# The head of a chunked fast-weight scan: later fetches of two chunks, and a root, sums and a rate sum moved back

### Which function is being tuned?

```python
x = x + gb * _L0_ffn(...)                       # rows of the experts, gathered back
h = _layernorm(x, axis=-1) * (1 + ca) + sa
q = silu(h @ Wq.T); k = silu(h @ Wk.T); v = h @ Wv.T      # 16 heads of 64
lr = sigmoid(h @ Wlr.T) * 1e-3; wd = sigmoid(h @ Wbeta.T) * 0.9   # means over a chunk
def step(W_in, W_out):                          # for each chunk of 64 tokens
    p_q = softmax(q @ W_in);  o = p_q @ W_out
    p = softmax(k @ W_in);    a = v @ W_out.T
    grad_out = -p.T @ v;      g_z = -(p * a - p * sum(p * a))
    grad_in = k.T @ g_z
    W_in = wd_in * W_in - lr_in * grad_in
    W_out = wd_out * W_out - lr_out * grad_out
out = o @ Wo.T
```

### What does the change do?

GpSimd fetches groups 0 and 1, then waits for the first key's tanh, then fetches groups 2 and 3. The root of group 1 moves behind the first tanh of the rates, and its norm behind the first tile's first exponentials. VectorE takes group 2 and inverts the root of group 1 between the centring and the sums of the first tile (`i == -2`), no longer before the first silu and right behind it; the rates of group 0 are written one step later. TensorE sums the rates of group 0 behind the first tile's logits, no longer ahead of them.

```diff
@@ -581,7 +581,10 @@
             hold_gate(1, GA)
             hold_gate(1, GB)
             finish(pool, 2)
-            for n in range(4 * BP):
+            for n in range(2 * BP):
+                gather_back(n)
+            pool.wait_ge(tanh_k, 1)
+            for n in range(2 * BP, 4 * BP):
                 gather_back(n)
             pool.wait_ge(w_set, 16 * 80)
 
@@ -993,7 +996,6 @@
             first_norm(3).then_inc(group_normed, 1)
             act.wait_ge(group_turned, 2)
             first_hT_of(1)
-            group_root(1)
             act.wait_ge(group_turned, 3)
             first_hT_of(2)
             act.wait_ge(group_turned, 4)
@@ -1014,6 +1016,7 @@
                     k_tanh(i + 1)
                 if i == -1:
                     group_tanh_of(0)
+                    group_root(1)
                 if 0 <= i - 1 < TU:
                     w_outT_out(i - 1)
                 if 0 <= i - 1 < TU:
@@ -1028,7 +1031,7 @@
                     second_root(c)
                     if c == NC - 4:
                         act.activation(junk, ln_eps, ACT.Exp)
-                if (c := group_of(i, 5, 1)) is not None:
+                if (c := group_of(i, 5, 2)) is not None:
                     group_norm(c)
                 if (c := group_of(i, -10, 0, NC - 3)) is not None:
                     second_norm(c)
@@ -1046,6 +1049,8 @@
                     oT_of(TU)
                 if i + 1 >= 0:
                     exponentials(i + 1, 0)
+                if i == -1:
+                    group_norm(1)
                 if i + 2 < TZ:
                     q_tanh(i + 2)
             second_norm(NC - 3)
@@ -1493,7 +1498,6 @@
             group_rate(0)
             group_take(1)
             group_measure(1)
-            group_take(2)
             for i in range(-3, TU - 1):
                 if i >= 0:
                     mean(i)
@@ -1511,6 +1515,9 @@
                     centre(i + 2, 0)
                 if i + 2 >= 0:
                     centre(i + 2, 1)
+                if i == -2:
+                    group_rate(1)
+                    group_take(2)
                 if i + 2 >= 0:
                     add_up(i + 2, 0)
                 if i >= 0:
@@ -1519,9 +1526,8 @@
                 if i + 2 >= 0:
                     add_up(i + 2, 1)
                 k_silu(i + 3)
-                if i == -3:
+                if i == -2:
                     group_rates_out(0)
-                    group_rate(1)
                 if (c := group_of(i, 8, 2)) is not None:
                     group_rate(c)
                 if (c := group_of(i, -8, 0, NC - 3)) is not None:
@@ -2094,7 +2100,6 @@
                     project(2 * i - TU + 1, 0, 3, pe_pk)
                 if i == 0:
                     group_tokens(0)
-                    group_sum(0)
                 if i >= 2:
                     pe.wait_ge(ktok_out, i - 1)
                     after(pe, wout_new, i - 5)
@@ -2121,6 +2126,8 @@
                     logits_of(i, 0)
                     after(pe, ptok_out, i - 1)
                     logits_of(i, 1)
+                    if i == 0:
+                        group_sum(0)
                 else:
                     last_logits(2 * i - TU)
                     if i < TZ - 1:
```

### What did one profiled run look like?

The page is one execution under the profiler, slowest core; times in us unless marked ns, Lnnn a source line. Parts: engine busy times, 40 slices in busy tenths (PEclk is TensorE's granted clock), DMA queues, the critical chain, the costliest instruction groups (busy, mean ns, idle before and its releaser), DMA issues.

```text
span 836.9 us, 34414 instructions
## 1 busy us (share of the span) xinstructions
PE 734.4 (88%) x14942; PEld 677.1 (81%) x14943; DVE 633.4 (76%) x1053; ACT 480.4 (57%) x766; POOL 604.8 (72%) x446
## 2 busy tenths in 40 slices
PE   6877768944898999999999999999999998886997
PEld 5757567834788888998899988999888998785897
DVE  5754544625797898999999998999999998856215
ACT  4525304624584675677668666757766765637520
POOL 5642347777287979988989988898788988831750
PEclk9687659996899999999999999999999999975999
DMA  7832133421034000000000000000000000052128
GB/s 182 233 80 58 51 90 92 97 56 49 5 88 125 6 7 7 6 9 7 7 7 7 9 16 4 4 16 4 3 17 3 3 5 16 17 193 82 51 74 269
DMA packets 61599, 43.02 MB, mean 51 GB/s; under 512 B 22272, under 2 KB 54288, under 8 KB 61456
## 3 DMA queue, kind: packets, MB, share of 16 engines
q1 hardware_dynamic: 58128, 34.07, 14.6%
q0 software_dynamic: 3328, 6.82, 3.3%
HBM read 26.72 MB, written 14.16 MB: 49 GB/s over the span
## 4 chain that ended last, share of the span: by engine, by line
PE 65%; issue 10%; DVE 8%; POOL 7%; ACT 4%; DMA 2%; SPq 1%; POOLq 1%; DVEq 0%; ACTq 0%
PE psum L1905 18%; PE psum L1960 7%; PE psum L2005 7%; PE psum L1938 6%; PE psum L1996 4%; PE psum L1953 4%; PE psum L1967 4%; POOL arena L578 3%; PE psum L1975 3%; ACT arena L1073 2%; PE psum L1946 2%; PE psum L2256 2%; PE psum L2232 2%; PE psum L2221 1%; PE psum L2037 1%
## 5 line engine op out<-in xcount | busy, mean ns | idle before, releaser
L1905 PE MATMUL psum<-hT,w_qkv 128*128 128x128 f32 x1408 | 173.5, 280 | 1.6 <-DVE arena L1441 1.1
L1905 PEld LDWEIGHTS psum<-hT,w_qkv 128*128 128x128 f32 x1408 | 164.1, 194 | 4.8 <-DVE arena L1441 1.3
L626 POOL TENSOR_TENSOR arena<-arena,small 128x1024 f32<-128x1024 f32 x56 | 106.0, 1914 | 49.6 <-DVE small L1454 49.5
L605 POOL TENSOR_TENSOR arena<-arena 128x1024 f32<-128x1024 f32 x56 | 106.7, 1905 | 13.8 <-ACT arena L956 13.0
L591 POOL TENSOR_TENSOR arena<-arena 128x1024 f32<-128x1024 f32 x56 | 106.5, 1902 | 0.0
L1447 DVE TENSOR_REDUCE small<-arena 128x16 f32<-128x1024 f32 x60 | 73.1, 1219 | 8.9 <-ACT arena L945 6.6
L1435 DVE TENSOR_REDUCE small<-psum 128x16 f32<-128x1024 f32 x60 | 72.9, 1214 | 3.5 <-PE psum L2005 3.4
L630 POOL TENSOR_TENSOR arena<-arena 128x1024 f32<-128x1024 f32 x28 | 65.9, 2353 | 13.0 <-DVE arena L1474 12.9
L925 ACT ACTIVATE arena<-psum 128x1024 f32<-128x1024 f32 x28 | 28.7, 1026 | 73.4 <-PE psum L1905 73.4
L1441 DVE TENSOR_TENSOR arena<-psum,small 128x1024 f32<-128x1024 f32 x60 | 70.4, 1213 | 0.1
L945 ACT ACTIVATE arena<-arena 128x1024 f32<-128x1024 f32 x60 | 63.2, 1053 | 7.3 <-DVE arena L1441 7.1
(11 more groups left out here) (327 smaller groups left out, 1684.7 us busy)
## 6 DMA issues: line engine op xcount, KB each, us to landing
y_rows<-hT SPq DMA_DIRECT2D x8, 512.0 KB
arena<-y_rows SPq DMA_DIRECT2D x8, 512.0 KB, 8.3
o_rows<-arena SPq DMA_DIRECT2D x9, 256.0 KB, 2.3
x_sb<-in_L_attn_u SPq DMA_DIRECT2D x8, 256.0 KB, 4.6
arena<-in_W_inT SPq DMA_DIRECT2D x16, 128.0 KB
arena<-in_W_out SPq DMA_DIRECT2D x64, 32.0 KB
h_rows<-arena SPq DMA_DIRECT2D x4, 512.0 KB, 3.2
h_rows<-hT SPq DMA_DIRECT2D x8, 256.0 KB, 2.4
```

Source lines behind the costliest of these rows:

```text
L605: pool.tensor_tensor(x3, x3, lr[:, tile_of(t) * 32 + k * H:tile_of(t) * 32 + k * H + H].unsqueeze(2).to_broadcast([P, H, D]), ALU.mult).th ...
L626: pool.tensor_tensor(z4, z4, r3.unsqueeze(3).to_broadcast([P, 8, 2, CH]), ALU.mult).then_inc(done, 1)
L1905: mm = pe.matmul(ps[bank][:, p * P:(p + 1) * P], w_qkv[:, j * HD + p * P:j * HD + (p + 1) * P], hT[:, at:at + P], start=True, stop=True)
```

### How fast was the old version?

| | |
|---|---|
| measured time, median of 3 | 839.42 us |
| the profiled execution | 838.64 us, span 836.9 us |
| TensorE busy | 734.4 us, 88% of the span |
| VectorE busy | 633.4 us, 76% |
| GpSimd busy | 604.8 us, 72% |
| ScalarE busy | 480.4 us, 57% |
| the chain that ended last | TensorE 65%, issue 10%, VectorE 8%, GpSimd 7%, ScalarE 4% |

### What did the forecast say?

It took the filling scan as paced by a chain through TensorE, ScalarE and VectorE, what follows as bound by TensorE. 839.42 + 2.5 (later second logits) + 0.2 (longer pause) = 842.1 us, range 840.6 to 843.3.

### Faster or slower?

Slower: a run takes 0.57% more time than it did.

The changed kernel takes 845.46 us, the median of 30 runs (841.20 to 851.32), against 841.39 us for the kernel before in 30 runs beside it (834.16 to 847.60). The ratio is 1.0057 with a 95% interval of 1.0039 to 1.0076, which is 4.8 us of 841.39 (3.3 to 6.4); the medians differ by 4.1 us. It is slower, by a little over half a percent.

A forecast was written before the change was run, and what follows sets the result against it.

The forecast's parts named there:

- The first tile gains nothing: At the head, the moved take (2.14 us) and rate (0.36 us) stood in VectorE's waits; first logits start when they did.
- The rival that the early fetches slow this path: GpSimd's and the queues' early fetches slow the first chunk's path more than shown; time 839.4 us; within 0.3% had 0.42.
- The second logits come 2.50 us later: Take and rate, 2.14 + 0.36 us, land on gapless VectorE between first tile's centring and sums, delaying TensorE's second logits.
- ScalarE's norm runs beside VectorE's take and adds nothing: On ScalarE the late norm delays the second tile's tanh by about 2.2 us, beside the 2.5 us, not added.
- The late fetches arrive in time, and the rate sum has slack: Third chunk's fetches land by about 213.2, before VectorE wants them; rate sum behind the logits delays a projection with slack.
- The longer pause of TensorE costs 0.2 us: TensorE's longer pause ahead of the second logits may make them somewhat slower: 0.2 us.
- The shift reaches the end almost whole: After the scan's fill TensorE bounds in its own order, so a shift at the head reaches the end almost whole.
- the rival that later waits take the delay up: The lost 2.5 us are taken up in waits later in the fill; time 839.4 us; within 0.3% had 0.42.
- The base: Time of the kernel before, 839.42 us, to which the forecast added its terms.

The follow-up runs named there:

- the one with only the small moves: The kernel before with only the root of group 1, the rate sum and the rates' writing late; 842.01 us, ratio 0.9999 (0.9971 to 1.0027).
- the single delay: The kernel before with the first tile's exponentials added up three times on VectorE, twice into unused columns, nothing moved; 845.73 us, ratio 1.0051.

### Why the direction was right and the size too small

The main cause: the change puts 2.3 us of work into a stretch of VectorE that has no gap. The rate and the take of later groups, 217.40 to 219.73 us in the trace, now stand between the first tile's centring and its sums, and the second tile's logits wait for what follows. A kernel with nothing moved, but two needless sums of 1.2 us each at that place, took 845.73 us, a ratio of 1.0051 (1.0026 to 1.0076) to the kernel before; the change itself gave 1.0057 (1.0039 to 1.0076). Within the intervals that is the whole loss.

**The first tile gains nothing: right.** The first logits start 22.75 us from the first fetch, and 22.94 and 23.00 in two traces of the kernel before. The take and the rate had stood there in waits of VectorE. The rival that the early fetches slow this path finds nothing either: with all fetches early, six traces have these logits at 22.67 to 23.00 us, with the last ones late two have them at 22.73 and 22.75.

**The second logits come 2.50 us later: nearly right.** They started 2.1 to 2.4 us later (36.77 us from the first fetch, against 34.67 and 34.40), so the term for the moved work was right to a few tenths.

**ScalarE's norm runs beside VectorE's take and adds nothing: right, and it is more than that.** With the take and the fetches put back and only the rate and the norm late, VectorE stood idle 1.50 us for the tanh behind the norm, the second logits came 1.9 us later and the kernel lost 2.7 us (0.6 to 4.9). With the take and its fetches alone late they came 2.1 us later and it lost 3.3 us (1.4 to 5.2). With both late they came 2.4 us later. The two delays don't add up, since two engines are held up beside each other, and undoing one of them doesn't mend the change.

**The late fetches arrive in time, and the rate sum has slack: right.** VectorE did not wait for the rows. With the root, the rate sum and the rates late, and nothing else, the ratio was 0.9999 (0.9971 to 1.0027).

**The longer pause of TensorE costs 0.2 us: the step that failed.** The prediction gave no row for this term. The 64 matmuls of the second logits took 1.98 us at a granted clock of 1.00, and 3.23 to 3.69 us at 0.50 to 0.58, near 1.2 GHz, so the slow clock costs 1.3 to 1.7 us. Behind a pause of 2.63 or 2.64 us the clock had stayed up in a second trace of the kernel before and in the one with only the small moves, and had fallen in the first trace, on which the prediction rested. Behind the pauses of 4.4 to 7.1 us of the five kernels held up it was low each time. The prediction had priced the pause against the one trace in which the kernel before paid for it already, and against that trace 0.2 us is what it cost (3.58 less 3.36). Counted against the trace in which it didn't, the change ends its second logits 3.7 us later (40.27 less 36.57), 2.1 us by the later start and 1.6 us by the clock. The Trainium skill (TensorE: Matmul & The Clock Gate, the section on the HAM clock gate) has the array at 1.2 GHz when it has been idle and at 2.4 GHz after sustained work; these stretches show both levels, and show that the same pause of 2.64 us may end at either.

**The shift reaches the end almost whole: right.** The double delay, needless sums of 4.6 us at the same place, put the start of the second logits 4.4 us and their end 6.1 us later than in the second trace of before, and cost 6.0 us (3.9 to 8.1) of time. So the rival that later waits take the delay up falls. For the change the same count gives 3.7 us at the end of the second logits against 4.8 us measured (3.3 to 6.4), for the single delay 3.6 against 4.3 (2.2 to 6.4). What is left, about 1 us for the change, has no shown cause. The time from the first tile's output to the 28th's, both where VectorE multiplies it by its gate, grew from 478.27 us to 480.32 in the changed kernel, but a second trace of the kernel before needed 481.06. Over all eight traces it is 477.77 to 481.06 us without and 479.55 to 481.07 with a delay at the head; that neither shows nor excludes an effect of 1 us. The first account of the missing 2 us, that they lie in TensorE's stops within its instruction stream, isn't borne out.

**The base.** The prediction started from 839.42 us, the median of 3 runs; the kernel before came to 841.39 us in 30. Of the 3.4 us by which 842.1 us was too low, 2.0 are this base and 1.4 the difference between the forecast +2.7 and the +4.1 between the medians.

What stays open is how often the kernel before keeps its clock through the pause of 2.64 us. Two traces, one of each kind, don't say; they put the true cost at the end of the second logits between 2.6 and 3.7 us, and the measured 4.8 us (3.3 to 6.4) fits the upper end best. The granted clock on record for each run points the same way. Twice the share missing from it, times the span, is the time at the lower level: 135.5 us on average (standard error 0.7) in 69 runs of the kernel before, 141.0 us (1.0) in 32 of the changed kernel. As an estimate, these 5.5 us more at half speed are worth up to 2.7 us. They count the whole span, though, and don't say in which stretches they lie.

### What carries over to other kernels?

Work that stands in a wait is free where it is; moving it to a later place is a gain only if what waits behind it was waiting for it, so look for idle time (in brackets in a row of the timeline) at both ends, at the old place and at the new one. When a move lengthens a pause of TensorE at the head of a pipeline, price the work behind the pause at both clock levels, and don't take the level from one trace of the kernel before. When one trace is set against another, measure from an event just ahead of the change, and take a second trace of the unchanged kernel before a small growth later on is explained.

### What did the runs show of the hardware?

- A pause of 2.64 us of TensorE was followed by a granted clock of 0.57 in one trace, and one of 2.63 us by 1.00 in another of the same kernel (and 1.00 in a third, with work of other engines moved). Within the pause the record still showed 0.92 to 1.00 (0.85 in the pause of 7.14 us). The 64 small matmuls took 3.36 us and 1.98 us.
- TensorE stops at places of its own stream where nothing releases it: in one burst of 64 matmuls (L1996 of before) the stop came after 17 of them, 2.09 us long in the first trace of before and 2.38 us in the changed kernel, at the same place. From the first tile's output to the 28th's such stops came to 15.1, 16.7 and 17.8 us in the three traces without a delay at the head and to 17.3 to 19.0 us in the five with one. The ranges overlap, and these traces don't decide whether a delay adds to them.
- A table load of ScalarE took 1.28 us and the next activation began 0.02 us behind it:

```profile
209.14 1.28 ACT L900 ACT_TABLE_LOAD   x1
...
210.44 0.30 ACT L900 ACTIVATE small<-small 128x4 f32<-128x4 f32 x1
```

The moved root needs this load and one back, and both were over before the wait of 4.34 us ended in which ScalarE stood for the first centring; no cost of them shows.
